# Last stage of a transformer block: bias by a matmul, scaling on ScalarE, rounding on VectorE, part of its input fetched during attention

### What is the reference?

```python
x = x + attention(layernorm(x))            # 16 heads, window of 128 to either side
h = layernorm(x)
w_scale = mean(abs(weight)); q_weight = sign(weight) * (abs(weight) > 0.5 * w_scale)
i_scale = max(abs(h)) / 127.0              # over the whole tensor
q_input = clip(round(h / i_scale), -128.0, 127.0)
x = x + (q_input @ q_weight.T) * w_scale * i_scale + bias
```

### Which lines change?

The last stage is rewritten. ScalarE does shift and scale in one operation from x1 with a per-row scale and offset. VectorE adds and subtracts the rounding constant in one operation and writes bf16; the clip is gone. The bias, divided by the output scale and split into two parts that sit in two partitions, enters each product's PSUM bank by one more matmul against a constant that picks these two rows. VectorE's result then adds x1 as loaded, and writes to a separate ring; GpSimd does nothing in the stage. The maximum over partitions is a transpose on TensorE and a reduction on VectorE. The rings grow: 24 blocks of input, four of scaled rows, four of integers either way, three banks each for transposes and products. Sixteen blocks of x1 are loaded during the last chunk of attention into new SBUF, eight more when the last scores are done. All 64 blocks are written out as straight code, without loops.

```diff
-PAIRS = 4
-YR = 2 * PAIRS
-AHEAD = 4
+Y_IN = 24
+Y_EARLY = 16
+Y_OUT = 8
+Y_AHEAD = 4
+Y_BANKS = 3
...
@@ SyncE: during the last chunk, behind each load of the residual
+                        if last:
+                            for p in range(q * Y_EARLY // 2 // CB, (q + 1) * Y_EARLY // 2 // CB):
+                                load_y(p)
...
@@ SyncE: behind attention
+            sp.wait_ge(qk_done, BLOCKS * HEADS)
+            for p in range(Y_EARLY // 2, Y_IN // 2):
+                load_y(p)
...
+            for p in range(BLOCKS // 2):
+                sp.wait_ge(y_done, p * 2 + 2)
+                if p + Y_IN // 2 < BLOCKS // 2:
+                    load_y(p + Y_IN // 2)
+                store_y(p)
...
@@ GpSimd
-                nc.gpsimd.tensor_tensor(y_base_pair[i], y_in_pair[i], bias_f[:, :].unsqueeze(1).to_broadcast([P, 2, D]),
-                                        ALU.add).then_inc(y_biased, 1)
...
-            nc.gpsimd.partition_all_reduce(small[:, 5:6], small[:, 4:5], P, bass.bass_isa.ReduceOp.max).then_inc(tail_pool, 1)
...
@@ ScalarE
-                nc.scalar.activation(int_rows[:, i4 % 2, :], y_t[i4], ACT.Relu, bias=unround[:, :]).then_inc(y_int, 1)
...
-                nc.scalar.activation(int_cols[:, i, :], y_bank_t[i], ACT.Identity, bias=unshift[:, :]).then_inc(y_copied, 1)
...
+            def affine(b):
+
+                act.wait_ge(y_loaded[b // 2 % (Y_IN // 2)], 16 * (b // Y_IN + 1))
+                act.wait_ge(y_int, count(b - Y_AHEAD + 1))
+                nc.scalar.activation(y_t[b % Y_AHEAD], y_in[b % Y_IN], ACT.Identity, bias=y_offset[:, b + 1:b + 2],
+                                     scale=q_scale[:, b + 1:b + 2]).then_inc(y_affine, 1)
+
+            def copy_ints(b):
                 act.wait_ge(y_turned, b + 1)
+                act.wait_ge(y_mm, count(b - len(int_cols) + 1))
+                nc.scalar.copy(int_cols[b % len(int_cols)], y_bank_t[b % Y_BANKS]).then_inc(y_copied, 1)
+
+            for b in range(Y_AHEAD):
+                affine(b)
+            for b in range(BLOCKS):
+                copy_ints(b)
+                if b + Y_AHEAD < BLOCKS:
+                    affine(b + Y_AHEAD)
...
@@ VectorE
-            dve.wait_ge(tail_pool, 1)
+            dve.wait_ge(tail, 5)
+            nc.vector.tensor_copy(wide, small[:, 4:5].to_broadcast([P, P])).then_inc(peak_wide, 1)
+            dve.wait_ge(peak_turned, 1)
+            nc.vector.tensor_reduce(small[:, 5:6], t_bank[0][:, 0:P], AX_X, ALU.max).then_inc(tail, 1)
...
+            def round_off(b):
+
+                dve.wait_ge(y_affine, b + 1)
+                dve.wait_ge(y_turned, count(b - len(int_rows) + 1))
+                nc.vector.tensor_scalar(int_rows[b % len(int_rows)], y_t[b % Y_AHEAD], ROUND, ROUND, ALU.add,
+                                        ALU.subtract).then_inc(y_int, 1)
+
+            def result(b):
                 dve.wait_ge(y_mm, b + 1)
+                dve.wait_ge(y_stored[b // 2 % (Y_OUT // 2)], 16 * (b // Y_OUT))
+                nc.vector.scalar_tensor_tensor(out=y_out[b % Y_OUT], in0=y_bank_m[b % Y_BANKS][:, :], scalar=small[:, 8:9],
+                                               in1=y_in[b % Y_IN], op0=ALU.mult, op1=ALU.add).then_inc(y_done, 1)
...
+            for b in range(BLOCKS):
+                result(b)
+                if b + Y_AHEAD < BLOCKS:
+                    round_off(b + Y_AHEAD)
...
@@ TensorE
+                bank = y_bank_m[b % Y_BANKS]
+                pe.wait_ge(y_done, count(b - Y_BANKS + 1))
+                nc.tensor.matmul(bank[:, :], pick_r[:, :], bias_rows[:, :], start=True, stop=False)
                 pe.wait_ge(y_copied, b + 1)
                 for t in range(KT):
+                    last = nc.tensor.matmul(bank[:, :], int_cols[b % len(int_cols)][:, t * P:(t + 1) * P], ternary[:, t, :],
+                                            start=False, stop=(t == KT - 1))
...
+            pe.wait_ge(bias_made, 4)
+            for b in range(BLOCKS):
+                multiply(b)
+                if b + 2 < BLOCKS:
+                    turn_ints(b + 2)
```

More of the change, by code:

```diff
@@ L48 @@
 ROUND = 1.5 * 2.0 ** 23
-QMAX, QMIN = 127.0, -128.0
+QMAX = 127.0
+TINY = 1e-30
 PLAN = {0: ["Q2"], 1: ["Q3"], 2: ["X0", "O"], 3: ["X1", "V0"], 4: ["X2", "V1"], 5: ["X3", "K0"], 6: ["O"],
@@ L122, in preln_block_kernel @@
         x_res = sb("x_res", [P, 2, D], F32)
+        x1_early = sb("x1_early", [P, Y_EARLY, D], F32)
         bias_v = sb("bias_v", [P, D], F32)
@@ L140, in preln_block_kernel @@
         epsilon = sb("epsilon", [P, CB], F32)
-        unround = sb("unround", [P, 1], F32)
-        unshift = sb("unshift", [P, 1], F32)
+        pick = sb("pick", [P, P], F32)
+        pick_r = sb("pick_r", [P, P], F32R)
+        bias_rows = sb("bias_rows", [P, D], F32R)
         x1_stat = sb("x1_stat", [P, 2, CB, 4], F32)
@@ L148, in preln_block_kernel @@
         peak = sb("peak", [P, 2, BLOCKS + 1], F32)
+        y_offset = sb("y_offset", [P, BLOCKS + 1], F32)
         banks = [ctx.enter_context(nc.psum_tensor(f"bank{i}", [P, 512], F32)) for i in range(8)]
@@ L198, in preln_block_kernel @@
         tail = sem("tail")
[L199 to L202, removed]
+        peak_wide = sem("peak_wide")
+        peak_turned = sem("peak_turned")
+        bias_made = sem("bias_made")
+        y_scaled = sem("y_scaled")
+        y_loaded = [sem(f"y_loaded{i}") for i in range(Y_IN // 2)]
+        y_affine = sem("y_affine")
         y_int = sem("y_int")
-        y_biased = sem("y_biased")
         y_turned = sem("y_turned")
@@ L208, in preln_block_kernel @@
         y_done = sem("y_done")
-        y_stored = [sem(f"y_stored{i}") for i in range(PAIRS)]
+        y_stored = [sem(f"y_stored{i}") for i in range(Y_OUT // 2)]
         def count(value):
@@ L263, in preln_block_kernel @@
         wf_stage = x_in
[L264 to L275, removed]
+        late = keys_t[:, :, :].rearrange("p g n -> p (g n)").rearrange("p (b n) -> p b n", n=D)
+        y_in_pair = [x1_early[:, i:i + 2, :] for i in range(0, Y_EARLY, 2)]
+        y_in_pair += [late[:, i:i + 2, :] for i in range(0, Y_IN - Y_EARLY, 2)]
+        y_in = [y_in_pair[i // 2][:, i % 2, :] for i in range(Y_IN)]
+        flat_t = probs_t[:, :, :].rearrange("p a b -> p (a b)")
+        y_t = [flat_t[:, i * D:(i + 1) * D] for i in range(Y_AHEAD)]
+        y_out_pair = [v[:, 2 * i:2 * i + 2, :] for i in range(Y_OUT // 2)]
+        y_out = [v[:, i, :] for i in range(Y_OUT)]
+        wide = spread[:, 0, :, :].rearrange("p h d -> p (h d)")
+        int_rows = [att[:, i, :, :].rearrange("p g r -> p (g r)").bitcast(BF16)[:, j * D:(j + 1) * D]
+                    for i in range(2) for j in range(2)]
+        int_cols = [queries_t[:, i, :].bitcast(BF16)[:, 0:D] for i in range(GROUPS)]
+        y_bank_t = [banks[i][:, 0:D // 2].bitcast(BF16) for i in range(Y_BANKS)]
+        y_bank_m = [banks[Y_BANKS + 2 + i] for i in range(Y_BANKS)]
         def previous_out(c, first, last, q):
@@ L316, in _, with load_y @@
             load_x(1)
-            def load_y(p, i):
-                sp.dma_start(y_in_pair[i], out_blocks[:, bass.ds(p * 2, 2), :]).then_inc(y_loaded[i], 16)
+            def load_y(p):
+                i = p % (Y_IN // 2)
+                sp.dma_start(y_in_pair[i], out_blocks[:, p * 2:p * 2 + 2, :]).then_inc(y_loaded[i], 16)
             def store_x1(b, parity, done):
@@ L334, in step @@
                             load_x(c + 2)
[L335 to L338, removed]
                     if kind == "O":
@@ L361, in _, with store_y @@
             sp.wait_ge(x1_stored[1], 16 * BLOCKS // 2)
[L363 to L368, removed]
+            def store_y(p):
+                i = p % (Y_OUT // 2)
+                sp.dma_start(out_blocks[:, p * 2:p * 2 + 2, :], y_out_pair[i]).then_inc(y_stored[i], 16)
+            for p in range(BLOCKS // 2):
                 sp.wait_ge(y_done, p * 2 + 2)
[L370 to L384, removed]
+                if p + Y_IN // 2 < BLOCKS // 2:
+                    load_y(p + Y_IN // 2)
+                store_y(p)
+            for i in range(Y_OUT // 2):
+                sp.wait_ge(y_stored[i], 16 * (BLOCKS // Y_OUT))
         @block.gpsimd
@@ L411, in _ @@
             made(nc.gpsimd.memset(epsilon[:, :], EPS))
-            made(nc.gpsimd.memset(unround[:, :], -(ROUND + QMIN)))
-            made(nc.gpsimd.memset(unshift[:, :], QMIN))
+            made(nc.gpsimd.memset(pick[:, :], 0.0))
+            pool.wait_ge(consts, n_const)
+            made(nc.gpsimd.memset(pick[0:1, :], 1.0))
+            made(nc.gpsimd.memset(pick[DH:DH + 1, :], 1.0))
             pool.wait_ge(consts, n_const)
@@ L424, in _ @@
             made(nc.gpsimd.tensor_copy(ident_b[:, :], ident[:, :]))
+            made(nc.gpsimd.tensor_copy(pick_r[:, :], pick[:, :]))
             assert n_const == N_CONST
@@ L487, in _ @@
             x1_power(CHUNKS - 1, 0, CB)
[L489 to L493, removed]
```

(104 more changed lines are left out.)

### Where does the old version spend its time?

One profiled execution on the slowest core, in us unless ns is written; L12 is line 12 of the kernel. 1 busy time (PEld: TensorE's weight loads), 2 busy tenths in 40 slices (PEclk: granted clock), 3 DMA queues, 4 the chain that ended last, 5 costly groups with the idle time before them and its releaser, 6 DMA issues.

```text
span 1802.5 us, 47831 instructions
## 1 busy us (share of the span) xinstructions
PE 1699.2 (94%) x15312; PEld 1216.5 (67%) x15312; DVE 1328.3 (74%) x3964; ACT 1114.8 (62%) x2955; POOL 354.9 (20%) x498
## 2 busy tenths in 40 slices
PE   7999999999999999999999999999999999974666
PEld 6677777777777777777777777777777777652222
DVE  5677777777676767777777767777777766775998
ACT  2566666666666656666666666666666666652655
POOL 1011111111111111211111111112111111113554
PEclk9999999999999999999999999999999999997987
DMA  4000101010101001010101000010101010012765
GB/s 164 25 25 30 42 25 42 21 48 25 48 25 44 18 27 48 20 42 25 49 25 48 25 33 31 25 49 25 37 25 48 25 48 13 25 48 76 234 231 198
DMA packets 48659, 93.00 MB, mean 52 GB/s; under 512 B 4512, under 2 KB 4512, under 8 KB 48416
## 3 DMA queue, kind: packets, MB, share of 16 engines
q1 hardware_dynamic: 48416, 89.93, 14.9%
HBM read 56.37 MB, written 33.55 MB: 50 GB/s over the span
## 4 chain that ended last, share of the span: by engine, by line
PE 86%; DVE 7%; issue 5%; ACT 1%; DMA 0%; POOL 0%; DVEq 0%; SPq 0%; POOLq 0%; ACTq 0%
PE bank L964 21%; PE bank L886 13%; PE bank L888 13%; PE bank L887 13%; PE bank L951 11%; PE bank L981 11%; DVE probs_t L833 2%; DVE probs_t L838 2%; PE bank L968 2%; PE bank L897 1%; PE bank L1033 1%; DVE probs L738 1%; DMA probs<-in_L_attn_wk_dram 0%; DVE xt_lo L633 0%; DVE v L843 0%
## 5 line engine op out<-in xcount | busy, mean ns | idle before, releaser
L557 ACT ACTIVATE probs<-probs,neg_max 128x384 f32<-128x384 f32 (+1 forms) x1024 | 609.2, 597 | 69.7 <-DVE neg_max L738 65.9
L738 DVE CUSTOM_DVE_ANT_0 probs<-bank,mask 128x384 f32<-128x384 f32 (+1 forms) x1024 | 510.1, 535 | 81.7 <-PE bank L951 81.1
L543 ACT COPY probs_t<-bank 128x384 f32<-128x384 f32 (+1 forms) x512 | 238.2, 465 | 477.8 <-PE bank L964 477.2
L964 PE MATMUL bank<-ident,probs 128*128 128x128 f32 x2944 | 439.0, 284 | 12.1 <-issue 7.0
L964 PEld LDWEIGHTS bank<-ident,probs 128*128 128x128 f32 x2944 | 315.2, 142 | 189.4 <-issue 119.6
L724 DVE COPY probs_t<-bank 128x384 f32<-128x384 f32 (+2 forms) x512 | 311.1, 608 | 75.2 <-PE bank L964 65.5
L455 POOL COPY spread<-inv_sum 128x128 f32<-128x128 f32 x256 | 74.6, 291 | 922.2 <-DVE inv_sum L728 606.7
L951 PE MATMUL bank<-keys_t,queries_t 32*128 32x384 f32 (+2 forms) x2304 | 232.9, 483 | 0.8 <-DVE v L642 0.8
L981 PE MATMUL bank<-probs_t,v 128*32 128x128 f32 x5888 | 215.3, 278 | 9.3 <-issue 5.2
L981 PEld LDWEIGHTS bank<-probs_t,v 128*32 128x32 f32 x5888 | 146.4, 110 | 97.8 <-issue 91.8
L557 ACT ACTIVATION_READ_ACCUMULATOR probs<-probs,neg_max 128x1 f32 x1024 | 192.4, 188 | 0.0
(11 more groups left out here) (103 smaller groups left out, 2437.6 us busy)
## 6 DMA issues: line engine op xcount, KB each, us to landing
x_in<-in_L_attn_x_dram SPq DMA_DIRECT2D x16, 1024.0 KB, 5.4
x_res<-in_L_attn_x_dram SPq DMA_DIRECT2D x64, 256.0 KB, 2.6
out_dram<-x_res SPq DMA_DIRECT2D x64, 256.0 KB, 2.1
out_dram<-v SPq DMA_DIRECT2D x32, 512.0 KB, 3.0
x_in<-out_dram SPq DMA_DIRECT2D x16, 512.0 KB, 3.8
probs<-out_dram SPq DMA_DIRECT2D x16, 512.0 KB, 3.7
probs<-in_L_attn_wk_dram SPq DMA_DIRECT2D x1, 1024.0 KB, 8.3
probs_t<-in_L_attn_wv_dram SPq DMA_DIRECT2D x1, 1024.0 KB, 10.8
```

What stands on the lines that cost most here:

```text
L543: nc.scalar.copy(probs_t[:, parity, h * WIN + keys[0] * P:h * WIN + keys[1] * P], t_bank[0][:, keys[0] * P:keys[1] * P]).then_inc(out_even, 1)
L557: nc.scalar.activation(probs[:, j, cols], probs[:, j, cols], ACT.Exp, bias=neg_max[:, j:j + 1], scale=-1.0, accum_out=row_sum[:, j:j + 1]) ...
L738: nc.vector.tensor_tensor_reduce(out=probs[:, j, cols], in0=scores[h][:, cols], in1=mask[:, cols], scale=-SCALE, scalar=FAR, op0=ALU.add, ...
L964: last = nc.tensor.transpose(t_bank[h % 2][:, j * P:(j + 1) * P], probs[:, parity * HG + h, j * P:(j + 1) * P], ident[:, :])
```

### What were the times without the change?

| what | us or share |
|---|---|
| median of 3 runs (1802.77 to 1805.08) | 1804.55 |
| the profiled execution, its own time | 1804.29 |
| its span | 1802.5 |
| last matmul of attention's output ends, about | 1639.2 |
| first shift of the last stage starts | 1651.1 |
| last result ends, about | 1799.2 |
| TensorE, VectorE, ScalarE busy, of the span | 94%, 74%, 62% |
| one rounding (L838) near 1705: 0.41 us beside no GpSimd addition, 1.91 us beside one | |

### What was expected?

TensorE was to bound the last stage, DMA second: 109 us plus 7 for the low clock makes 116 instead of 148. With 5.5 us from the maximum, 1804.5 - 32 - 5.5 = 1767 us, range 1750 to 1786.

### Faster or slower?

The edit saved 3.1% of the run time.

The kernel now takes 1747.45 us (median, 1746.41 to 1747.99) against 1803.66 us before; the ratio is 0.9689, 95% interval 0.9672 to 0.9706. That is 56 us less. The two profiled executions (spans 1802.5 and 1745.4 us) divide like this; starts and ends are read from the timelines.

What follows compares the result with a forecast made beforehand.

Steps and rivals of the forecast that it cites:

- VectorE set the pace, and the additions made it slow: Last stage before: VectorE takes about 2.3 us a block, its rounding averaging 952 ns against 0.41 beside GpSimd's bias additions.
- the size of TensorE's block: Last stage after: transposes, products and bias product add to 1.83 us, with overlap perhaps 1.7 us; 64 blocks take 109 us.
- the start at half clock: Start of the last stage: the clock likely starts low, some five blocks at 1.4 us more each, 7 us.
- the way to a slower kernel by 1.2 GHz: Last stage: clock stays at 1.2 GHz, TensorE 3.3 us a block or 211 us, time near 1860 us; slower given 0.04.
- the maximum over partitions: Before the last stage: a transpose and short reduction of about 2 us replace a 7.3 us gap and reduction, gaining 5 to 6.
- the DMA limit: Last stage, second limit: perhaps 330 GB/s at most, 1.6 us a block for 40 blocks; at only 260 GB/s, about 1780 us.
- the prefetch during attention: Last chunk of attention: 4 MB of reads spread over it should not be noticed by attention.

### Why was the prediction right in direction and too small?

**The main cause of the outcome** is that GpSimd's bias additions no longer hold up VectorE. Each took about 2.5 us for a pair of blocks, and VectorE's rounding and shift stretched beside them. With the additions alone cut to one column, everything else as before, the kernel took 1757.25 us against 1804.96: 48 of the 56 us. VectorE's rounding fell from 952 to 417 ns and its shift from 759 to 542 ns, 64 times each, which is 48 us. With additions of the old size put back beside the new stage, where nobody waits for them, the kernel rose by 27.5 us to 1774.93. The additions are worth less there than 48 us, since VectorE has only two operations a block left and slack under TensorE's pace; so how the 56 us divide depends on which part is changed first.

**The other 8 to 10 us** (56 less 48, or 1757.25 less 1747.45) come from the rest of the change: without the stretching VectorE would still have set 1.45 us a block with its three operations, and moving shift and scale to ScalarE leaves TensorE's 1.39 us. The stage is 93.4 us instead of 101.6; 64 x 0.06 = 4 us of that are the pace, and the other 4 lie in the stage's start, where no run tells the causes apart. The new maximum takes 1.2 us instead of 6.3. These two are read from single traces, not run alone, and they add to 13 us: the profiled execution with small additions, 1760.17 us, was the slowest of its four, so part of this is the spread between executions.

**Right: VectorE set the pace, and the additions made it slow.** The prediction read this from the roundings of 0.41 and 1.91 us in the trace of the kernel before, and the two runs above confirm it:

```profile
1701.18 2.69 POOL L494 TENSOR_TENSOR v<-x_in,bias_f 128x1024 f32<-128x1024 f32 x1 [1.72 <-DMA out_dram<-v]
1702.24 1.91 DVE L838 TENSOR_SCALAR probs_t<-probs_t 128x512 f32<-128x512 f32 x1
...
1705.19 0.41 DVE L838 TENSOR_SCALAR probs_t<-probs_t 128x512 f32<-128x512 f32 x1
...
1705.60 2.67 POOL L494 TENSOR_TENSOR v<-x_in,bias_f 128x1024 f32<-128x1024 f32 x1 [1.73 <-DMA out_dram<-v]
...
1706.64 1.91 DVE L838 TENSOR_SCALAR probs_t<-probs_t 128x512 f32<-128x512 f32 x1
```

Both long roundings end 0.28 us after the addition beside them (1704.15 after 1703.87, 1708.55 after 1708.27).

**Wrong: the size of TensorE's block.** The prediction added the rows of transposes, products and bias matmul to 1.83 us and said "with pipeline ends that overlap perhaps 1.7 us". It is 1.39 us by the starts in the trace after. This is the step that failed: it allowed 0.13 us a block for the overlap of the rows, which is 0.44 us, and 64 x 0.31 = 20 us. That this is the whole of 1767 - 1747 is in part luck, as the other terms missed both ways: the start of the stage cost 2.6 us less than forecast, and the way to the stage gained 2.3 us where 5.5 were forecast (4.8 us, less the 2.5 by which attention ended later in the profiled execution). Of the rows, 1.04 us of four products costs 0.88 and 0.39 us of four transposes costs about 0.19. Issuing the bias matmul a second time cost 0.245 us (15.7 us for 64), where its row says 0.40.

The trace of before could have shown this. VectorE's three groups add to 156.9 us in a stage of 148.1, and its rows of 0.54, 0.74 and 0.41 us start 0.46, 0.66 and 0.33 us apart. On TensorE, attention's f32 products with rows of 0.4 us start 0.23 us apart, and four products of the last stage take 0.87 us to the start of the transposes:

```profile
1638.07 0.39 PE L888 MATMUL bank<-wo_hi,att_lo 128*128 128x512 f32 x1
...
1638.30 0.40 PE L886 MATMUL bank<-wo_hi,att_hi 128*128 128x512 f32 x1
...
1688.02 1.03 PE L1033 MATMUL bank<-ternary,att 128*128 128x512 bf16 x4 [0.25 <-ACT att L594]
1688.89 0.39 PE L1025 MATMUL bank<-ident_b,att 128*128 128x128 bf16 x4
```

The Trainium skill, TensorE: Matmul & The Clock Gate, section "Back-to-back issue gap", gives about 216 ns as the gap of an isolated matmul of 512 columns, and about 131 ns for a stream of weight loads and matmuls. The four products here are such a stream, and the trace has 0.88 / 4 = 0.22 us: it agrees with the first figure and not with the second.

**Too large: the start at half clock.** The prediction put 7 us on it. All that the stage needs beyond 64 x 1.39 = 89 us, the half clock (0.79 from 1650 to 1660), the first block's fill and the last result together, is 4.4 us. After 1660 the clock was at 1.00 to the end, so the way to a slower kernel by 1.2 GHz did not come about. Its price had a slip: twice 1.7 us is 3.4 us a block and not 3.3, which gives 1869 us in place of 1860.

**Right: the maximum over partitions.** 5 to 6 us were forecast from a gap of 7.3 us on GpSimd. VectorE waited 6.3 us before and 1.2 us after, 5.2 us less; from the last x1 to the stage's first operation 4.8 us are gained, since the stage now also prepares an offset per row.

**Wrong, without harm: the DMA limit.** The prediction took 330 GB/s at most from the busy share of 0.76 at 253 GB/s. The kernel after moved 379 GB/s at a share of 1.03, one block in 1.38 us, which is TensorE's pace and not a limit of the DMA engines: with the bias matmul left out they moved 407 GB/s at 1.05, and the kernel took 1736.75 us. Then they were a limit, as VectorE waited 6.4 us for stores. So a share near 1 did not mean that no more could be moved (349 GB/s at 1.01, 379 at 1.03, 407 at 1.05).

**Neither cost nor gain: the prefetch during attention.** With all loads behind attention the kernel took 1746.41 us against 1747.45; an effect of about 1 us either way would not show. In that run the first load is issued at 1642.3 us and the stage's first operation starts at 1646.4 without a wait for it, and the DMA engines, at 392 to 407 GB/s from 1650 to 1710, then keep up with TensorE, though VectorE waits 5.1 us for stores where the kernel after has no such wait.

### What carries over to other kernels?

Where an engine works without idle time, price a block by the distance between starts of like rows, not by the sum of the rows' lengths: each length contains an end that the next one covers, here 0.08 us for VectorE and 0.15 to 0.2 us for TensorE. A trace of the old kernel has such pairs of starts wherever an engine works without a gap, even in another stage. Look for operations of one kind with two lengths, as 0.41 and 1.91 us, and at what else runs beside the long ones; a GpSimd operation that nobody waits for can still be the dearest in the stage. Before adding early loads, check whether the first loads land in a gap that is there anyway.

### What did the runs show of the hardware that was not expected?

- A VectorE rounding from SBUF to SBUF that started inside a GpSimd addition ended 0.28 us after the addition did, in the kernel before and with the additions put back (2.15 us beside an addition of 2.37, 0.41 without). The result with its first input in PSUM kept 0.74 us.
- One core moved up to 407 GB/s between HBM and SBUF with loads and stores mixed, at a DMA share of 1.05.
- ScalarE's scaling of 128x512 f32 with a scale and an offset per row took 0.81 us, against 0.72 us for the old Relu with a bias alone, which wrote bf16 and not f32; its copy of the integers took 0.58 us, against 0.67 us for the old one with a bias.
- With the bias matmul left out, ScalarE ran without a gap from 1658 to 1690 us with its blocks 1.18 us apart throughout, and yet its rows grew, the copy from 0.57 to 0.70 us and the scaling from 0.82 to 0.95; after the first gap they were 0.57 and 0.81 again. A row's length here is not the engine's time for the work.
